# Softmax probabilities of a decoder layer's cross-attention: transposes and exponentials by PSUM bank instead of by bank pair, with the order of the work around them changed

## The chip, the cores and the metric

One Trainium2 chip, eight of its cores. Every core runs the same program on an eighth of the batch and exchanges nothing with the others. The metric is the device time in microseconds (us) of the slowest core. A core has TensorE (PE, matrix products; its weight loads are listed as PEld), VectorE (DVE), ScalarE (ACT), GpSimd (POOL) and SyncE (SP, which issues most DMAs). Each engine runs its own instructions in the order in which they are written, and waits on semaphores for the others.

## The reference

A decoder layer with three residual steps, each followed by a layer norm without weights. All is float32.

```
x = layernorm(x + retention(x))        # 16 heads of 16, xpos rotation, decay, per-head norm, silu gate, W_O
x = layernorm(x + cross(x, ctx))       # 32 query heads of 8, 8 key/value groups, softmax over 64 positions
x = layernorm(x + ffn(x))              # 256 -> 1024 -> 256, exact gelu, ternary weights:
                                       # w_q = sign(w) * (|w| >= 0.7 * mean(|w|))
# cross(q, c):
score = einsum('bhqd,bhkd->bhqk', qh, kh) / sqrt(8)
attn  = softmax(score)
out   = einsum('bhqk,bhkd->bhqd', attn, vh)  @ Wfc.T + bfc
```

There are 64 sequences of 64 tokens with 256 features, so 8 sequences or 512 tokens for a core.

## The kernel before, in words

A core's 512 tokens are two blocks n = 0, 1 of 256 tokens, and each block is two token tiles t = 0, 1 of 128. Every engine's program is a list of calls of small functions, written out by hand: this list sets the order of the work, and semaphores (`S[...]`) join the engines. `done`, `tile_done` and `part_done` are waits for a step of a block, of a tile and of a quarter or half tile.

PSUM has eight banks: `big` (four), `pair0` (two) and `pair1` (two).

Cross-attention of a tile (n, t): `cross_scores` (TensorE) writes the scores of all 32 heads to the four banks of `big`. Then, for each half (16 heads), VectorE does `softmax_max` and `softmax_shift` (score minus maximum, to `e_sb`, which lies in heads_a), TensorE `prob_transposes` (eight 128x128 transposes, L483, to both banks of `pair0`) and ScalarE `exponent` (one exponential over both banks, L771, to `pT`, which lies in heads_b). `prob_values` (L504, 64 small products) multiplies them with the values, a column of ones giving the sums; `weight_inverses` and `normalize` (VectorE) divide, `mixed_transposes` and `mixed_out` turn the result, and `cross_out` (L526) is the output product. `e_sb[n]` and `pT[n]` belong to a block, so its two tiles share them:

```
if t == 1:
    tile_done(eng, "pv", n, 0)      # exponent: pT[n] is free when tile 0's product is done
```

The norm of step k is `norm_sum`, `norm_stats`, `norm_moments`, `norm_eps` (VectorE), `norm_rstd` (GpSimd, a power) and `norm_apply` (VectorE). The normalised rows of step 2 are transposed (`x2_transposes`) and split in a high part T_hi (`high_part`, ScalarE, L635) and a low part T_lo (`low_part`, VectorE, L878), since products here are made of two rounded parts each. `feed_forward(n, u)` (L547) does a quarter u of the 1024 hidden features into bank u of `big`; `gelu` (L785) and `gelu_high` on ScalarE and `gelu_low` on GpSimd (L1225) make the parts h_hi and h_lo of block 0; for block 1 VectorE makes both (`second_high`, `second_low`). `hidden_out` (L563) is the second product.

The ternary weights need the mean size of w1 and of w2: `weight_sizes` (VectorE) sums both over the columns, and `weight_means` (TensorE, one product with a constant matrix) over the partitions; `second_sizes` (ScalarE) also replaces w2 by its absolute value, and `second_mask` compares it with the threshold.

## Time and profile before

| | us |
|---|---|
| three timed runs | 120.37, 121.69, 122.77; median 121.69 |
| profiled execution | 119.55 |
| span of its slowest core (core 1), first to last instruction | 117.2 |
| spans of all cores | 113.0 to 117.2 |
| busy in the span: PE, DVE, ACT, POOL | 90.4, 78.7, 53.5, 37.4 |

How rows are read: a table by stretches gives the stretch (us from the start), its length, then for PE, PEld, DVE, ACT and POOL the busy us with the number of instructions, then the TensorE clock granted as a share of 2.4 GHz (0.50 is the low level of 1.2 GHz), the busy share of the DMA engines and GB/s. A timeline row gives the start, the time until its instructions ended, engine, line, output and inputs, their number, and in brackets the idle time of the engine before it and what ended it.

The span leaves out what lies before the first and after the last instruction, here 119.55 - 117.2 = 2.35 us. Busy time is a sum over the whole span; which engine the end waits for changes from stretch to stretch.

### The profile page before, as it was taken

To read this page: it belongs to the slowest core of one execution; us is meant where nothing else is said; L and a number is where in the kernel's file an instruction comes from. 1 tells how busy PE (TensorE), PEld (TensorE's weight loads), DVE (VectorE), ACT (ScalarE), POOL (GpSimd) and SP (SyncE) were. 2 spreads that over 40 slices of the span, in tenths; PEclk is the share of its full clock that TensorE was granted. 3 is DMA by queue.
4 is the path that set the end of the run, shared out by engine and by line. 5 is a ranking of instruction groups with operands and counts; after the bars stand their busy time and mean duration, and the time that the engine had idled before them with its cause. 6 is when DMAs were issued, how large, how long until landed. Compare 5 with 4: busy or idle time off the path is not lost.

```text
span 117.2 us, 2879 instructions; the slowest of 8 cores (113.0 to 117.2 us)
## 1 busy us (share of the span) xinstructions
PE 90.4 (77%) x1207; PEld 79.5 (68%) x1207; DVE 78.7 (67%) x145; ACT 53.5 (46%) x90; POOL 37.4 (32%) x49
## 2 busy tenths in 40 slices
PE   0099989469999897949996978851999974979920
PEld 0199979358698795825985947751999863969910
DVE  4359779998953899997978999732020144177962
ACT  4342096954739783479625051156405550208200
POOL 8601520700300440994000059300040729502021
PEclk9999999968999999999999999999555799599998
DMA  3998999991000000000000000000000000000022
GB/s 88 241 260 273 306 286 322 228 292 66 6 0 6 3 3 6 0 0 0 0 6 0 6 0 0 6 0 0 0 0 0 6 0 0 0 0 0 0 89 89
DMA packets 7179, 7.58 MB, mean 65 GB/s; under 512 B 1536, under 2 KB 6272, under 8 KB 7168
## 3 DMA queue, kind: packets, MB, share of 16 engines
q1 hardware_dynamic: 6752, 7.02, 20.9%
q10 hardware_dynamic: 416, 0.39, 1.0%
q8 instruction: 9, 0.15, 0.5%
q14 instruction: 2, 0.02, 0.1%
HBM read 6.89 MB, written 0.52 MB: 63 GB/s over the span
## 4 chain that ended last, share of the span: by engine, by line
PE 50%; DVE 16%; ACT 11%; POOL 9%; issue 8%; DMA 3%; POOLq 0%; DVEq 0%; ACTq 0%
PE pair L504 8%; PE big L547 8%; PE pair L483 6%; PE big L302 6%; PE pair L563 6%; ACT heads_b L771 5%; PE pair L368 4%; POOL w1q L1200 4%; PE pair L302 4%; DMA xT_in<-in_xt 3%; POOL rstd L1192 3%; PE pair L289 2%; POOL w_lo L1225 2%; PE pair L526 2%; DVE T_lo L878 2%
## 5 line engine op out<-in xcount | busy, mean ns | idle before, releaser
L771 ACT ACTIVATE heads_b<-pair 128x1024 f32<-128x1024 f32 x8 | 8.2, 1024 | 15.9 <-PE pair L483 10.9
L785 ACT ACTIVATE q_par<-big,b_sb 128x256 f32<-128x256 f32 x16 | 6.7, 471 | 14.0 <-PE big L547 13.0
L1192 POOL TENSOR_TENSOR rstd<-rstd,minus_half 128x1 f32<-128x1 f32 x12 | 6.6, 561 | 19.9 <-DVE rstd L979 19.9
L995 DVE TENSOR_REDUCE e_max<-big 128x16 f32<-128x1024 f32 x8 | 9.7, 1216 | 1.5 <-PE big L463 1.5
L547 PE MATMUL big<-T_hi,w1q 128*128 128x256 f32 x32 | 8.2, 342 | 3.1 <-DVE T_lo L878 3.1
L504 PEld LDWEIGHTS pair<-vx_bd,heads_b 128*64 128x64 f32 x256 | 9.4, 160 | 1.7 <-issue 1.6
L504 PE MATMUL pair<-vx_bd,heads_b 128*64 128x18 f32 x256 | 9.7, 227 | 1.0 <-ACT heads_b L771 1.0
L1225 POOL TENSOR_TENSOR w_lo<-q_par,w_hi 128x512 fp32r<-128x512 f32 x4 | 5.1, 1270 | 16.3 <-ACT w_hi L635 16.3
L1003 DVE TENSOR_TENSOR heads_a<-big,e_max 128x1024 f32<-128x1024 f32 x8 | 9.8, 1223 | 0.2
L483 PE MATMUL pair<-ident,heads_a 128*128 128x128 f32 x64 | 8.7, 278 | 1.3 <-ACT heads_b L771 1.2
L483 PEld LDWEIGHTS pair<-ident,heads_a 128*128 128x128 f32 x64 | 6.9, 141 | 3.2 <-ACT heads_b L771 2.3
L1210 POOL TENSOR_TENSOR w2q<-w2q,w_ge 128x512 fp32r<-128x512 f32 x4 | 4.5, 1156 | 14.3 <-DVE w_ge L1034 14.3
L547 PE MATMUL big<-T_lo,w1q 128*128 128x256 f32 x32 | 7.8, 333 | 0.9 <-DVE T_lo L878 0.9
L547 PEld LDWEIGHTS big<-T_hi,w1q 128*128 128x128 f32 x32 | 6.2, 232 | 3.4 <-DVE T_lo L878 3.3
L563 PE MATMUL pair<-w2q,w_hi 128*128 128x256 f32 x32 | 6.8, 316 | 1.6 <-POOL w_lo L1225 1.6
L302 PE MATMUL big<-T_hi,w_hi 128*128 128x256 f32 x8 | 2.6, 432 | 5.6 <-ACT w_hi L635 5.6
L547 PEld LDWEIGHTS big<-T_lo,w1q 128*128 128x128 f32 x32 | 6.2, 235 | 1.1 <-DVE T_lo L878 1.1
L368 PE MATMUL pair<-heads_a,v_kx 128*32 128x64 f32 x256 | 4.8, 222 | 2.6 <-issue 1.9
L563 PEld LDWEIGHTS pair<-w2q,w_hi 128*128 128x128 f32 x32 | 5.5, 223 | 1.8 <-POOL w_lo L1225 1.8
L563 PE MATMUL pair<-w2q,w_lo 128*128 128x256 f32 x32 | 6.5, 308 | 0.0
L368 PEld LDWEIGHTS pair<-heads_a,v_kx 128*32 128x32 f32 x256 | 4.0, 110 | 3.5 <-issue 2.6
L1200 POOL TENSOR_TENSOR w1q<-w_ge,w_le 128x512 fp32r<-128x512 bf16 x4 | 4.5, 1157 | 4.4 <-DVE w_le L1030 4.4
(136 smaller groups left out, 234.5 us busy)
## 6 DMA issues: line engine op xcount, KB each, us to landing
w_raw<-in_w SPq DMA_DIRECT2D x2, 1024.0 KB, 12.0
xT_in<-in_xt SPq DMA_DIRECT2D x2, 256.0 KB, 4.7
decay<-in_c_decay SPq DMA_DIRECT2D x1, 512.0 KB, 7.7
cT_in<-in_ct SPq DMA_DIRECT2D x2, 256.0 KB, 6.9
x_in<-in_x SPq DMA_DIRECT2D x2, 256.0 KB, 11.0
out<-x_b SPq DMA_DIRECT2D x3, 128.0 KB, 1.8
heads_a<-in_wqk ACTq DMA_DIRECT2D x1, 256.0 KB, 4.0
heads_a<-in_wqk SPq DMA_DIRECT2D x1, 256.0 KB, 5.3
```

The lines of the kernel that those rows point to most:

```text
L302: mm = eng.matmul(o[:, oc, :], a[:, w, kc, cols], b[:, kc, :], start=(u == 0 and kc == 0), stop=(u == 2 and kc == KC - 1))
L368: mm = eng.matmul(banks[n][1][32 * r:32 * r + 32, c, t * P + b * SEQ:t * P + (b + 1) * SEQ], v_par[n][:, par, b, t, c * P + 32 * r:c * P + ...
L483: mm = eng.transpose(banks[0][r][:, q // 2, q % 2 * P:(q % 2 + 1) * P], flat[:, at:at + P], ident[:, :])
L504: mm = eng.matmul(pv_heads[n][t][b * SEQ:(b + 1) * SEQ, head:head + 2, :] .rearrange("p h e -> p (h e)"), pT[n][:, r, c, jj, b * SEQ:(b + ...
L547: mm = eng.matmul(big[:, u, oc, :], w1q[:, kc, fc * P:(fc + 1) * P], a[n][:, kc, :], start=(a is T_hi and kc == 0), stop=(a is T_lo and kc ...
L563: mm = eng.matmul(banks[n][t][:, 0, :], a[:, fc, t * P:(t + 1) * P], w2q[:, fc, :], start=(fc == 0 and a is h_hi), stop=(fc == FC - 1 and ...
L771: eng.activation(pT[n][:, 2 * half:2 * half + 2, :, :, :].rearrange("p r a b c -> p (r a b c)"), pairs[0][:, :, :, :].rearrange("p r a b - ...
L995: eng.tensor_reduce(e_max[n][:, heads], score_rows(half), AX.X, ALU.max).then_inc(S["xm"], 1)
L1003: eng.tensor_tensor(e_sb[n][:, heads, :], score_rows(half), bcast(e_max[n][:, heads], 2, SEQ), ALU.subtract).then_inc(S["xd"], 1)
L1192: eng.tensor_tensor(r, r, minus_half[:, 0:1], ALU.pow).then_inc(S[f"po{k}"], 1)
L1200: mm = eng.tensor_tensor(o[:, cols], w1_ge[:, cols], w1_le[:, cols], ALU.subtract)
L1225: eng.tensor_tensor(h_lo[:, part, :], h_sb[0][:, u % 2, :, :], h_hi[:, part, :], ALU.subtract)\
```

## The change

- Transposes and exponentials of the probabilities go by single banks. Each half is two rows r of eight heads: four transposes to bank r % 2 of `pair0`, then an exponential of 512 columns. Each row has its own semaphore count (`row_done`), and row r waits for the exponential of row r - 2 alone.
- `e_sb` and `pT` belong to the tile's number t and no longer to the block.
- w2's sizes are summed by ScalarE, in the instruction that makes the absolute values. Each weight has its own mean and threshold; that of w2 comes later, into a spare column of `pair1`, and `second_mask` is moved from behind normalize(0, 1) to behind normalize(0, 0).
- h_lo of block 0 is made by VectorE (`first_low`) and no longer by GpSimd.
- `hidden_out(1)` does quarters 0 and 1 for both tiles, then 2 and 3 for tile 0, then for tile 1; the last norm's steps are written tile by tile.
- Several calls change places: `ret_out(0)`, `ctx_keys(1)`, `variances(1)`, `squares(1)`, `gated(1)`, `prob_values(1, 1)`, `mixed_out`, the load of the Gelu table.

The core of the diff:

```diff
+        def row_done(eng, step, n, t, r):
+            eng.wait_ge(S[step], 8 * n + 4 * t + r + 1)
...
             def prob_transposes(n, t, half):
-                if half == 1:
-                    part_done(eng, "xp", n, 2 * t)
-                elif t == 1:
-                    part_done(eng, "xp", n, 1)
-                elif n == 1:
-                    part_done(eng, "xp", 0, 3)
-                else:
+                if n == 0 and t == 0 and half == 0:
                     done(eng, "vbd", 0)
                 part_done(eng, "xd", n, 2 * t + half)
-                flat = e_sb[n].rearrange("p h s -> p (h s)")
-                for r in range(2):
+                flat = e_sb[t].rearrange("p h s -> p (h s)")
+                for r in (2 * half, 2 * half + 1):
+                    if r >= 2:
+                        row_done(eng, "xp", n, t, r - 2)
+                    elif t == 1:
+                        row_done(eng, "xp", n, 0, r + 2)
+                    elif n == 1:
+                        row_done(eng, "xp", 0, 1, r + 2)
                     for q in range(4):
...
-                mm.then_inc(S["xt"], 1)
+                    mm.then_inc(S["xt"], 1)
...
             def exponent(n, t, half):
-                part_done(eng, "xt", n, 2 * t + half)
-                if t == 1:
-                    tile_done(eng, "pv", n, 0)
-                eng.activation(pT[n][:, 2 * half:2 * half + 2, :, :, :].rearrange("p r a b c -> p (r a b c)"),
-                               pairs[0][:, :, :, :].rearrange("p r a b -> p (r a b)"), ACT.Exp,
-                               scale=float(XD) ** -0.5).then_inc(S["xp"], 1)
+                if n == 1:
+                    tile_done(eng, "pv", 0, t)
+                for r in (2 * half, 2 * half + 1):
+                    row_done(eng, "xt", n, t, r)
+                    eng.activation(pT[t][:, r, :, :, :].rearrange("p a b c -> p (a b c)"),
+                                   banks[0][r % 2].rearrange("p a b -> p (a b)"), ACT.Exp,
+                                   scale=float(XD) ** -0.5).then_inc(S["xp"], 1)
...
-                eng.activation(w2_raw, w2_raw, ACT.Abs).then_inc(S["w_size"], 1)
+                eng.activation(w2_raw, w2_raw, ACT.Abs, accum_out=abs_sum[:, 1:2]).then_inc(S["w_size"], 1)
...
+                early = [(u, t, a) for u in (0, 1) for a in parts for t in tiles]
                 for u, t, a in ([(u, t, a) for t in tiles for u in quarters for a in parts] if n == 0 else
-                                [(u, t, a) for u in quarters for a in parts for t in tiles]):
+                                early + [(u, t, a) for t in tiles for u in (2, 3) for a in parts]):
```

How the lists change. Names are those of the program's buffers, with the block's number; a row is one kind of instruction and its count.

TensorE, from the transposes of the first half of tile (1, 1) to the first feed-forward quarter. heads_a is e_sb, heads_b is pT, x_in0 the normalised rows of block 0, o_q the divided result. Before:

```order
L483 MATMUL pair0<-ident,heads_a1 128x128 x8
L504 MATMUL pair1<-vx_bd,heads_b1 64x18 x32
L483 MATMUL pair0<-ident,heads_a1 128x128 x8
L279 MATMUL pair1<-ident,x_in0 128x128 x4
L515 MATMUL pair1<-ident,o_q1 128x128 x2
L547 MATMUL big<-T_hi0,w1q 128x256 x2
L547 MATMUL big<-T_lo0,w1q 128x256 x2
L547 MATMUL big<-T_hi0,w1q 128x256 x2
L547 MATMUL big<-T_lo0,w1q 128x256 x2
```

And now:

```order
L488 MATMUL pair0<-ident,heads_a1 128x128 x8
L511 MATMUL pair1<-vx_bd,heads_b0 64x18 x32
L488 MATMUL pair0<-ident,heads_a1 128x128 x8
L284 MATMUL pair1<-ident,x_in0 128x128 x4
L522 MATMUL pair1<-ident,o_q1 128x128 x2
L511 MATMUL pair1<-vx_bd,heads_b1 64x18 x32
L554 MATMUL big<-T_hi0,w1q 128x256 x2
L554 MATMUL big<-T_lo0,w1q 128x256 x2
L554 MATMUL big<-T_hi0,w1q 128x256 x2
```

The product of probabilities and values of tile (1, 1) (L504 before, L511 now) has moved ahead of the first feed-forward quarter, and tile (1, 0) now reads heads_b0 where (1, 1) reads heads_b1.

ScalarE, from the last exponentials to the second Gelu. T_hi0 is the high part of x2, gate_w1 the turned attention result of block 1, q_par0 the Gelu's output and w_hi its high part. Before:

```order
L771 ACTIVATE heads_b1<-pair0 128x1024 x2
L842 ACT_TABLE_LOAD
L635 ACTIVATE T_hi0<-pair1 128x512
L635 ACTIVATE gate_w1<-pair1 128x256
L785 ACTIVATE q_par0<-big,b1_sb 128x256 x2
L635 ACTIVATE w_hi<-q_par0 128x512
L785 ACTIVATE q_par0<-big,b1_sb 128x256 x2
L635 ACTIVATE w_hi<-q_par0 128x512
L635 ACTIVATE gate_w1<-pair1 128x256
```

And now:

```order
L779 ACTIVATE heads_b1<-pair0 128x512 x4
L643 ACTIVATE T_hi0<-pair1 128x512
L851 ACT_TABLE_LOAD
L643 ACTIVATE gate_w1<-pair1 128x256
L793 ACTIVATE q_par0<-big,b1_sb 128x256 x2
L643 ACTIVATE gate_w1<-pair1 128x256
L643 ACTIVATE w_hi<-q_par0 128x512
L793 ACTIVATE q_par0<-big,b1_sb 128x256 x2
L643 ACTIVATE w_hi<-q_par0 128x512
L793 ACTIVATE q_par0<-big,b1_sb 128x256 x2
```

The copy to T_hi0 has moved ahead of the table load, and the second copy to gate_w1 ahead of the first high part.

VectorE, from the epsilons of block 0's second norm (rstd) to the sums of block 1's (x_in1). Before:

```order
L979 TENSOR_SCALAR rstd<-bn2 128x1 x2
L1009 RECIPROCAL o_rec1<-pair1 128x32
L1013 TENSOR_TENSOR o_q1<-pair1,o_rec1 128x256
L986 TENSOR_SCALAR x_in0<-x_in0,bn2,rstd 128x256 x2
L878 TENSOR_TENSOR T_lo0<-pair1,T_hi0 128x512
L1009 RECIPROCAL o_rec1<-pair1 128x32
L1013 TENSOR_TENSOR o_q1<-pair1,o_rec1 128x256
L967 TENSOR_TENSOR x_in1<-pair1,x1_b1 128x256 x2
L971 BN_STATS bn6<-x_in1 128x6 x2
L975 BN_AGGR bn2<-bn6 128x2 x2
L979 TENSOR_SCALAR rstd<-bn2 128x1 x2
L986 TENSOR_SCALAR x_in1<-x_in1,bn2,rstd 128x256 x2
```

And now:

```order
L987 TENSOR_SCALAR rstd<-bn2 128x1 x2
L1011 TENSOR_TENSOR heads_a1<-big,e_max1 128x1024
L994 TENSOR_SCALAR x_in0<-x_in0,bn2,rstd 128x256 x2
L1017 RECIPROCAL o_rec1<-pair1 128x32
L1021 TENSOR_TENSOR o_q1<-pair1,o_rec1 128x256
L886 TENSOR_TENSOR T_lo0<-pair1,T_hi0 128x512
L1017 RECIPROCAL o_rec1<-pair1 128x32
L1021 TENSOR_TENSOR o_q1<-pair1,o_rec1 128x256
L1051 TENSOR_TENSOR w_lo<-q_par0,w_hi 128x512 x2
L975 TENSOR_TENSOR x_in1<-pair1,x1_b1 128x256
L1051 TENSOR_TENSOR w_lo<-q_par0,w_hi 128x512
L975 TENSOR_TENSOR x_in1<-pair1,x1_b1 128x256
```

The last shift (heads_a1) now stands behind the epsilons of x_in0, the normalising of x_in0 ahead of o_q1, and low parts (w_lo from q_par0; a fourth comes later) stand between the sums of block 1.

## Rows read from the trace of the kernel before

**Rows 1.** The page's head.
```profile
span 117.2 us, 2879 instructions; the slowest of 8 cores (113.0 to 117.2 us)
```

**Rows 2.** Table by stretches, core 1; us, busy time (instructions), clock, DMA.
```profile
54.10:60.60 6.50, 6.50 (x124) 5.73 (x124) 5.83 (x7) 3.37 (x3) 0.38 (x1) 1.00 0.01 3
...
67.10:78.60 11.50, 8.99 (x137) 7.50 (x136) 9.39 (x18) 3.96 (x5) 5.56 (x6) 1.00 0.01 1
78.60:81.70 3.10, 0.01 (x2) 0.01 (x1) 0.69 (x1) 2.56 (x4) 0.00 (x0) 1.00 0.00 0
81.70:94.40 12.70, 12.70 (x106) 11.93 (x107) 1.94 (x6) 4.68 (x10) 3.82 (x3) 0.60 0.01 1
94.40:103.00 8.60, 6.35 (x38) 5.71 (x37) 2.40 (x9) 2.07 (x4) 5.10 (x7) 0.80 0.00 0
```

**Rows 3.** Timeline of ScalarE; start, duration, line, what, idle before.
```profile
75.78 1.02 ACT L771 ACTIVATE heads_b<-pair 128x1024 f32<-128x1024 f32 x1 [5.07 <-PE pair L504]
...
79.03 1.28 ACT L842 ACT_TABLE_LOAD   x1
80.32 0.60 ACT L635 ACTIVATE T_hi<-pair 128x512 fp32r<-128x512 f32 x1
```

**Rows 4.** Timeline of VectorE, tile loop and after.
```profile
67.35 1.28 DVE L1034 TENSOR_SCALAR w_ge<-w_raw,thr 128x2048 bf16<-128x2048 f32 x1
68.55 1.22 DVE L995 TENSOR_REDUCE e_max<-big 128x16 f32<-128x1024 f32 x1
...
72.19 1.23 DVE L1003 TENSOR_TENSOR heads_a<-big,e_max 128x1024 f32<-128x1024 f32 x1
73.33 0.75 DVE L967 TENSOR_TENSOR x_in<-pair,x_b 128x256 f32<-128x256 f32 x2
...
76.45 0.72 DVE L986 TENSOR_SCALAR x_in<-x_in,bn,rstd 128x256 f32<-128x256 f32 x2
80.95 0.69 DVE L878 TENSOR_TENSOR T_lo<-pair,T_hi 128x512 fp32r<-128x512 f32 x1 [3.77 <-ACT T_hi L635]
```

**Rows 5.** Timeline of TensorE, tile loop and after.
```profile
57.62 2.05 PE L504 MATMUL pair<-vx_bd,heads_b 128*64 128x18 f32 x64
59.59 1.09 PE L483 MATMUL pair<-ident,heads_a 128*128 128x128 f32 x8
60.62 1.12 PE L463 MATMUL big<-v_kx,gate 32*64 32x256 f32 x32
...
67.10 1.12 PE L463 MATMUL big<-v_kx,gate 32*64 32x256 f32 x32
...
70.86 1.97 PE L526 MATMUL pair<-wfc_sb,gate_w 128*128 128x256 f32 x8 [1.26 <-ACT gate_w L635]
...
83.38 3.61 PE L504 MATMUL pair<-vx_bd,heads_b 128*64 128x18 f32 x64
```

**Rows 6.** Timeline of VectorE, block 0's y_g.
```profile
33.91 0.69 DVE L944 TENSOR_TENSOR y_g<-y_g,gate 128x512 f32<-128x512 f32 x1
```

**Rows 7.** Chain that ended last, in order of time; start, duration, what.
```profile
81.70 1.75 PE big L547 x8
...
96.25 1.26 POOL w_lo L1225
...
104.30 3.86 PE big L547 x30
```

**Rows 8.** Costliest groups of instructions: the Gelu.
```profile
L785 ACT ACTIVATE q_par<-big,b_sb 128x256 f32<-128x256 f32 x16 | 6.7, 471 | 14.0 <-PE big L547 13.0
```

**Rows 9.** Timeline of TensorE, second half of the feed-forward.
```profile
97.57 0.50 PE L563 MATMUL pair<-w2q,w_hi 128*128 128x256 f32 x2 [1.56 <-POOL w_lo L1225]
...
104.30 0.51 PE L547 MATMUL big<-T_lo,w1q 128*128 128x256 f32 x2 [0.87 <-DVE T_lo L878]
```

**Rows 10.** Timeline of VectorE, last norm.
```profile
111.79 0.76 DVE L967 TENSOR_TENSOR x_b<-pair,x 128x256 f32<-128x256 f32 x2 [0.54 <-PE pair L563]
```

**Rows 11.** Table by stretches of core 5.
```profile
78.00:80.00 2.00, 2.00 (x11) 1.79 (x9) 0.00 (x0) 1.03 (x2) 0.00 (x0) 0.50 0.00 0
```

More of the change, by code:

```diff
@@ L193, in build @@
                      for bank in pair] for pair in pv_bank]
-        mean_spot = big[:, 3, :, 0]
+        mean_spot = [big[:, 3, 0, 0:1], banks[1][0][:, 1, 254:255]]
         norm1_bank = [banks[0][0], banks[1][1]]
@@ L404, in ctx_values, with weight_means @@
                 mm.then_inc(S["vx_ps"], 1)
-            def weight_means():
+            def weight_means(k):
                 eng.wait_ge(S["w_zero"], 1)
-                eng.wait_ge(S["w_abs"], 2)
-                eng.matmul(mean_spot, all_mean[:, :], abs_sum[:, :], start=True, stop=True)\
+                done(eng, ("w_abs", "w_size")[k], 0)
+                eng.matmul(mean_spot[k], all_mean[:, :], abs_sum[:, k:k + 1], start=True, stop=True)\
                    .then_inc(S["w_abs_all"], 1)
@@ L497, in prob_values @@
                     done(eng, "x2Tl", 0)
-                part_done(eng, "xp", n, 2 * t + 1)
+                row_done(eng, "xp", n, t, 3)
+                if n == 0 and t == 0:
+                    weight_means(1)
                 for c in range(KC):
@@ L1000, in softmax_shift @@
                 part_done(eng, "xm", n, 2 * t + half)
-                if t == 1:
-                    part_done(eng, "xt", n, half)
-                eng.tensor_tensor(e_sb[n][:, heads, :], score_rows(half), bcast(e_max[n][:, heads], 2, SEQ),
+                if n == 1:
+                    row_done(eng, "xt", 0, t, 2 * half + 1)
+                eng.tensor_tensor(e_sb[t][:, heads, :], score_rows(half), bcast(e_max[n][:, heads], 2, SEQ),
                                   ALU.subtract).then_inc(S["xd"], 1)
@@ L1032, in second_mask, with first_low @@
             def second_mask():
-                done(eng, "w_size", 0)
+                done(eng, "w_thr", 1)
                 eng.tensor_scalar(w2_ge, w2_raw, thr[:, 1:2], None, ALU.is_ge).then_inc(S["w2_mask"], 1)
+            def first_low(u):
+                part = slice(2 * u, 2 * u + 2)
+                part_done(eng, "hh", 0, u)
+                eng.tensor_tensor(h_lo[:, part, :], h_sb[0][:, u % 2, :, :], h_hi[:, part, :], ALU.subtract)\
+                   .then_inc(S["hs"], 1)
             def second_high(u):
@@ L1111, in _ @@
             weight_inverses(0, 0)
+            second_threshold()
             normalize(0, 0)
+            second_mask()
             softmax_max(1, 0, 0)
@@ L1138, in _ @@
             normalize(1, 1)
+            first_low(0)
+            first_low(1)
             norm_sum(1, 2, 0)
+            first_low(2)
             norm_sum(1, 2, 1)
@@ L1146, in _ @@
             norm_eps(1, 2, 1)
+            first_low(3)
             norm_apply(1, 2, 0)
```

75 lines of the change are left out of this document (33 added, 42 removed).

## The prediction

> **What bounds the kernel now.** I read the page's head first, then the table by stretches, then the chain of waits, and last the timeline of each engine where the change moves something. The profiled execution took 119.55 us, 2.35 more than the 117.2 us span [rows 1], and the three timed runs have a median of 121.69. I make the sum against the profiled execution and then take it off the median.
>
> The stretches [rows 2] split the attention loop and what follows. From 54.1 to 60.6 TensorE is busy all the time (6.50 of 6.50) and from 67.1 to 78.6 for 8.99 of 11.50. From 78.6 to 81.7 it does nothing. From 81.7 to 94.4 it is busy all the time, but at a granted clock of 0.60, and from 94.4 to 103.0 it works 6.35 of 8.60 at 0.80. So the weak places are the hole before the first feed-forward product and what the hole does to the clock, not the transposes as such.
>
> The hole is a chain in the ScalarE rows [rows 3]: the exponential at 75.78 waited 5.07 us for the attention product of the tile before, because both token tiles of a block share one pT buffer; the table load follows at 79.03 (1.28 us), the copy to T_hi at 80.32. Only then come T_lo on VectorE (80.95, after an idle 3.77) and the first product at 81.70 [rows 4, 7].
>
> **The tile loop: pipelining by banks.** Before, eight transposes (1.09 us) and one exponential of 1024 columns (1.02) take turns [rows 3, 5]. The 512-column activation nearest to the new ones takes 0.60 (the T_hi copy) [rows 3]. Two of them cost 1.20 if they stood alone, and not less than the 1.02 of the single one, so ScalarE pays 0 to 0.2 us for each of eight pairs, 0 to 1.5 us in all; I take 0.1 each. It is hidden: ScalarE is the engine that waits here. In return the second group of four transposes runs under the first exponential, so transposes and exponentials of a tile end some 0.5 us earlier per half, and the product of probabilities and values, which waited for the last exponential, could start up to 1 us earlier per tile.
>
> How much of this reaches the end? VectorE answers. Per tile it does two maxima and two shifts of 1.22 to 1.23 each, so 4.9 us, and small operations between them; and no maximum of the next tile can start until the last shift is done and the new scores (1.12 us of TensorE) exist [rows 4, 5]. That is 4 x 1.22 + 1.12 + 0.1, about 6.1 us per tile against the 6.5 between the score products at 60.62 and 67.10. The change also puts the second mask (1.28) at an earlier tile, where the single bank of means also adds 0.3 us to TensorE ahead of the first product of values. Walking it tile by tile: shift of (0,1) ends at 60.3; TensorE, 0.3 later because of the mean, does the scores of (1,0) at 61.1; the mask runs until 62.5; four VectorE operations until 67.4; the scores of (1,1) from 67.45 to 68.5; the maximum of (1,1) at 68.55. Before, that maximum began at 68.55 too [rows 4]. So up to here the headline idea is worth **0** (bounds -0.4 and +0.5: the waiting of 0.36 per tile that goes, and the mean with the mask that come).
>
> The earlier reorderings are worth about nothing too. Sending block 0's output product ahead of ret_values(1,1) makes TensorE wait for the end of y_g at 34.60, where it would be free at 34.3 (+0.3) [rows 6], and saves the two short waits for x1 later; ScalarE's logarithm for block 1 moves behind TensorE's context keys to about 40.6, and with the exponential behind it the T_hi copy comes about 0.3 later. The products of block 0's queries wait for nothing else, so I take +0.1, bounds -0.3 and +0.5. Taking the absolute sum of w2 off VectorE (a 2048-column reduction) changes nothing: VectorE then waited for the scores anyway.
>
> **After the loop.** Here the change pays. With a pT of its own the exponentials of (1,1) no longer wait for the product of (1,0), and the moments of block 0's norm stand ahead of the last shift. From 68.55: maximum, shift, maximum to 72.2; sums, statistics and epsilon 1.9 (as from 73.33 before [rows 4]) to 74.1; last shift to 75.3, under which GpSimd takes the powers; normalised rows at 76.05 (before: 76.45 + 0.72 = 77.17). TensorE takes the last eight transposes at 75.35, the transposes of x2 by 76.9. ScalarE's last row of exponentials ends at 77.05, and T_hi follows at once, to 77.6, since the table load now stands behind it; T_lo to 78.35. Before, T_lo ended at 81.65. That is **3.3 us** earlier. The price: the product of values of (1,1) is put ahead of the first feed-forward quarter and also needs T_lo to be done (its bank held x2's transposes), so the quarter starts at 78.35 + 2.05 = 80.4, against 81.70.
>
> Now the block from there. Before it took 12.7 us at clock 0.60 and held the product of values (3.61 at the low clock, 2.05 at the full), four quarters of eight matmuls (1.75 for the first, low; 30 of them took 3.86 at the full clock, so about 1.0), two transposes 0.4 and an output product 1.97 [rows 2, 5, 7]. At the full clock and with the product of values ahead of it, 80.4 + 4 x 0.97 + 0.35 + 1.8 gives 86.4 for the end of the fourth quarter, where before it was 94.4: **-8.0**. Of this 3.3 is the shorter hole, the rest is the clock and small waits. ScalarE just keeps up: a pair of Gelu and a high copy are about 1.5 us per quarter (16 Gelu of 471 ns on average [rows 8]), from 81.4 to 87.8.
>
> The low parts go from GpSimd (1.26 each [rows 7]) to VectorE (0.69 for such a subtraction, the T_lo row). Before, TensorE waited 1.56 us for the last of them and started again at 97.57 [rows 9]. Now the last low part waits on VectorE behind sums and moments of block 1 and ends near 89.3, so TensorE still idles about 1.5 us. What goes is GpSimd's queue ahead of the powers of block 1: sums, powers and normalising end at 90.0, and with the second half of the product the stretch from the fourth quarter's end to the start of block 1's feed-forward is 5.9 us instead of 8.6: **-2.7**. The 0.87 us wait for T_lo behind the first two matmuls [rows 9] goes too, because T_lo is done at 91.7 and TensorE comes at 92.3: **-0.9**.
>
> **The end.** The last product now finishes token tile 0 some 1 us before tile 1, and its sum, statistics and epsilon run while TensorE is still at tile 1. Before, both sums started together at 111.79 after the last matmul [rows 10]. One sum, one statistics and one epsilon, about 0.85 us, leave the tail: **-0.85**.
>
> Sum at the full clock: +0.1 - 8.0 - 2.7 - 0.9 - 0.85 = -12.4.
>
> **The clock.** On core 1 the low level (1.2 GHz) was granted from just after the hole to about 92. What remains of idle time in the new order is 0.5 us before 75.35, 1.2 us before 78.35, and 1.5 us before 89.3. Core 5 was already at 0.50 from 78 to 80 [rows 11], behind a wait of the size of the second (1.2 us, ahead of its last transposes), and long before its own hole. The time is that of the slowest of eight cores, so I expect that at least one of them falls at about 78, under the product of values and the first quarters. At the low clock the product costs 3.61 - 2.05 = 1.56 more and a quarter 0.75 more: **+2.3** for the product and one quarter, which is my value; 0 if none falls, and +4.6 if the product and all quarters run low. Forecast: -12.4 + 2.3 = -10.1, so 107.1 us of span, 109.5 in such an execution, and 121.69 - 10.1 = **111.6 us** for the median.
>
> A rule against this change stands in the Trainium skill, "TensorE: Matmul & The Clock Gate", under "A second HAM failure mode: psum-queue depth-cycling": a TensorE that cycles through PSUM banks idles so often for moments that its clock swings between the levels. Rows 2 show full clock in the loop of before, with waits of whole exponentials; by the rule the new loop would lose what the third rival below gives.
>
> **The rivals.**
> (1) No core falls at 78: 121.69 - 12.4 = 109.3. For it: before, waits of 1.2 us at 70.9 [rows 5] left the clock full. Chance 0.2.
> (2) The slowest core falls for the product and all quarters, and again in the 1.5 us wait at 88 (half of 4 us of products more): +4.6 to +6.5, so 113.9 to 115.8. For it: the clock stayed at 0.60 over 12.7 us before. Chance 0.2.
> (3) The other side: by finer waits the clock falls already in the loop from 54.1 to 78.6. Its TensorE work there is about 21 us, and the product of values shows a factor of 1.76 between the clocks, so if all of it ran low it would cost 0.76 x 21 = 16 us less the 3.5 us of idle time that it would fill, +12.5, with the +4.6 after it: 121.69 - 12.4 + 17.1 = 126.4. It decides from about 17 us of TensorE work at the low clock. Against it: the full clock in those rows with longer waits. Chance 0.03.
> (4) The change doesn't do what it says: rows of exponentials and transposes still alternate, T_lo comes at 81 and the clock falls as before, so only the end and GpSimd's queue count: -2.7 - 0.85 = -3.6, so 118.1, up to 120 if VectorE's extra work eats part of it. Chance 0.07.
>
> **How the numbers follow.** The forecast has 0.5, and its own range is 110.3 to 113.2 (half of either clock cost). With (1) and (2) it is 0.9; the range takes in both and the loop's bounds: **108.3 to 116.0**. What two measurements of this kernel can tell from no change is about 2%, or 2.4 us. Faster than 119.3: 0.5 + 0.2 + 0.2 and a third of (4), and the little that lies between (2) and (4): 0.93. Within 2%: 0.04. Slower: 0.03.
>
> **What would show it.** Right: VectorE nearly without idle time from 61 to 75 and the maximum of (1,1) at about 68.5; the T_hi copy of x2 ahead of the table load, near 77; the first quarter at 80.4, ending the fourth before 89; a single hole of 1 to 2 us before the last part of the first output product; one sum of the last block starting 1 us before the other. Wrong: the first quarter after 81, or a clock under 0.8 from 80 to 90 on most cores (then rival 2), or under 1.0 between 54 and 76 (then rival 3).

## The result, and the profile after

The changed kernel takes 112.94 us in the median (112.87 to 113.32, four runs) against 121.44 (120.37 to 122.77), a ratio of 0.934 with a 95% interval of 0.924 to 0.943: 8.5 us less. The forecast was 10.1 less, 111.6 us. In some runs one half of the chip had a lower clock or the time lay well above the kernel's fastest; all medians, and the ratios to the kernel before, are those of the other runs, and a ratio is given where there were enough of them.

The experiments below were measured in three groups, each beside the kernel before and none beside the changed kernel itself, so a difference of one or two microseconds to 112.94 is weak evidence; they are compared mainly by stretches within their traces.

The page's head and the list of cores for the changed kernel (its slowest core is core 5):

```profile
span 110.9 us, 2892 instructions; the slowest of 8 cores (106.0 to 110.9 us)
...
PE 88.7 (80%) x1209; PEld 77.9 (70%) x1209; DVE 79.0 (71%) x149; ACT 54.3 (49%) x99; POOL 33.2 (30%) x45
```

```profile
core 1: 107.1 us, clock 0.972
...
core 5: 110.9 us, clock 0.926
```

The table by stretches of core 5, with the columns of [rows 2]: one tile of the loop, from the last score product to the last product of values, from there to block 0's second product (L571), from there to block 1's feed-forward, and that to TensorE's end:

```profile
62.70:68.90 6.20, 5.45 (x115) 4.50 (x114) 6.13 (x7) 2.61 (x6) 4.51 (x4) 1.00 0.01 3
68.90:80.30 11.40, 9.56 (x136) 8.19 (x136) 9.15 (x19) 5.70 (x11) 2.48 (x4) 0.87 0.01 1
80.30:91.40 11.10, 11.08 (x106) 10.83 (x107) 2.50 (x5) 5.13 (x12) 0.00 (x0) 0.67 0.01 1
91.40:98.00 6.60, 5.16 (x39) 4.38 (x38) 4.54 (x13) 2.32 (x5) 3.01 (x4) 1.00 0.00 0
98.00:106.00 8.00, 7.96 (x66) 7.66 (x64) 7.20 (x20) 3.36 (x8) 1.29 (x2) 1.00 0.04 14
```

Against [rows 2] the idle 3.1 us have shrunk to about one, the block that took 12.7 us at a clock of 0.60 takes 11.1 at 0.67 and now contains the product of values from its start, and the second product's stretch went from 8.6 to 6.6. VectorE is busy for 6.13 of the 6.20 us from 62.7 to 68.9.

ScalarE's timeline after the loop, where [rows 3] stood:

```profile
77.46 1.22 ACT L779 ACTIVATE heads_b<-pair 128x512 f32<-128x512 f32 x2 [2.81 <-PE pair L488]
78.94 0.60 ACT L643 ACTIVATE T_hi<-pair 128x512 fp32r<-128x512 f32 x1 [0.26 <-PE pair L284]
79.56 1.28 ACT L851 ACT_TABLE_LOAD   x1
```

T_hi follows the last exponentials and the transposes of x2; the table load is behind it. VectorE, against [rows 4]:

```profile
62.83 1.28 DVE L1046 TENSOR_SCALAR w_ge<-w_raw,thr 128x2048 bf16<-128x2048 f32 x1
64.02 1.22 DVE L1003 TENSOR_REDUCE e_max<-big 128x16 f32<-128x1024 f32 x1
...
70.17 1.22 DVE L1003 TENSOR_REDUCE e_max<-big 128x16 f32<-128x1024 f32 x1 [0.56 <-PE big L468]
...
75.43 1.23 DVE L1011 TENSOR_TENSOR heads_a<-big,e_max 128x1024 f32<-128x1024 f32 x1
...
79.57 0.69 DVE L886 TENSOR_TENSOR T_lo<-pair,T_hi 128x512 fp32r<-128x512 f32 x1 [1.55 <-ACT T_hi L643]
```

The mask (L1046) stands where the scores of (1,0) are waited for, the last shift (L1011) runs under GpSimd's powers, and T_lo starts 9.4 us after block 1's last tile's first maximum (70.17), where it was 12.4 before. TensorE, against [rows 5, 9]:

```profile
76.71 1.34 PE L488 MATMUL pair<-ident,heads_a 128*128 128x128 f32 x8 [0.83 <-DVE heads_a L1011]
...
80.32 3.61 PE L511 MATMUL pair<-vx_bd,heads_b 128*64 128x18 f32 x64 [0.99 <-DVE T_lo L886]
...
94.43 0.51 PE L571 MATMUL pair<-w2q,w_hi 128*128 128x256 f32 x2 [1.25 <-DVE w_lo L1051]
```

Its last eight transposes wait 0.83 us for a shift, not for an exponential, and run low themselves (1.34 instead of 1.09); then there are 0.99 us of hole, the product of values at the low clock (3.61), and later 1.25 us for the last low part. On the six cores whose transposes ran at the full clock the hole is 1.30 us; core 1:

```profile
78.21 2.05 PE L511 MATMUL pair<-vx_bd,heads_b 128*64 128x18 f32 x64 [1.30 <-DVE T_lo L886]
```

In the kernel before, core 1, the last eight transposes did wait for an exponential:

```profile
76.86 1.09 PE L483 MATMUL pair<-ident,heads_a 128*128 128x128 f32 x8 [1.18 <-ACT heads_b L771]
```

To set kernels side by side I use the same stretches of all eight cores, between instructions of their timelines. "Loop" is from the first score product to the first maximum of tile (1, 1); then to the first feed-forward quarter; to block 0's second product; to block 1's feed-forward; to TensorE's end; to the last normalising. Median of eight cores, in brackets the lowest:

| us | loop | to quarter | to 2nd product | to block 1's | to TensorE's end | tail |
|---|---|---|---|---|---|---|
| before | 23.06 | 13.15 (13.15) | 11.57 (11.18) | 7.20 (7.19) | 8.97 | 3.08 |
| after | 22.80 | 11.63 (11.63) | 7.39 (7.30) | 6.58 (5.56) | 7.97 | 2.76 |
| difference | -0.26 | -1.52 | -4.18 | -0.62 | -1.00 | -0.32 |

The differences sum to -7.9; the median core's whole way from the first score product to the last normalising is 67.55 us before and 59.14 after, 8.4 less. Ahead of the loop, from the first context keys to the first score product, the change costs +0.39 (12.82 before, 13.21 after).

### The profile page after: what moved, and what is told of

Same layout as the page of the kernel before. It is cut to its first block, busy times and chain, and to the rows that moved or that the text cites. A ratio compares the mean times of both kernels' runs of the same rounds, so it can differ in the third digit from the quotient of the medians.

```text
span 110.9 us, 2892 instructions; the slowest of 8 cores (106.0 to 110.9 us)
## 1 busy us (share of the span) xinstructions
PE 88.7 (80%) x1209; PEld 77.9 (70%) x1209; DVE 79.0 (71%) x149; ACT 54.3 (49%) x99; POOL 33.2 (30%) x45
## 4 chain that ended last, share of the span: by engine, by line
PE 35%; DVE 31%; issue 11%; ACT 8%; POOL 7%; DMA 5%; POOLq 1%; ACTq 0%; DVEq 0%
PE big L307 6%; DVE e_max L1003 6%; DVE heads_a L1011 6%; DMA heads_a<-in_wqk 5%; PE big L554 4%; POOL w1q L1222 4%; PE pair L373 3%; PE pair L511 3%; ACT q_par L793 3%; POOL rstd L1214 3%; PE pair L307 3%; PE pair L388 2%; ACT w_hi L643 2%; PE big L468 2%; PE pair L430 2%
## 5 line engine op out<-in xcount | busy, mean ns | idle before, releaser
L1214 POOL TENSOR_TENSOR rstd<-rstd,minus_half 128x1 f32<-128x1 f32 x12 | 7.4, 630 | 36.3 <-DVE rstd L987 36.3
L779 ACT ACTIVATE heads_b<-pair 128x512 f32<-128x512 f32 x16 | 8.8, 595 | 11.3 <-PE pair L488 11.2
L511 PEld LDWEIGHTS pair<-vx_bd,heads_b 128*64 128x64 f32 x256 | 9.4, 160 | 2.4 <-DVE T_lo L886 1.4
L511 PE MATMUL pair<-vx_bd,heads_b 128*64 128x18 f32 x256 | 9.7, 227 | 1.6 <-DVE T_lo L886 1.0
L1011 DVE TENSOR_TENSOR heads_a<-big,e_max 128x1024 f32<-128x1024 f32 x8 | 9.8, 1224 | 0.2
L571 PE MATMUL pair<-w2q,w_hi 128*128 128x256 f32 x32 | 6.4, 291 | 1.2 <-DVE w_lo L1051 1.2
L554 PE MATMUL big<-T_lo,w1q 128*128 128x256 f32 x32 | 7.3, 315 | 0.0
L307 PEld LDWEIGHTS big<-T_hi,w_hi 128*128 128x128 f32 x8 | 2.1, 325 | 6.7 <-issue 6.7
L1051 DVE TENSOR_TENSOR w_lo<-q_par,w_hi 128x512 fp32r<-128x512 f32 x4 | 2.8, 689 | 5.2 <-ACT w_hi L643 5.2
L571 PE MATMUL pair<-w2q,w_lo 128*128 128x256 f32 x32 | 6.2, 285 | 0.0
L571 PEld LDWEIGHTS pair<-w2q,w_hi 128*128 128x128 f32 x32 | 4.8, 190 | 1.6 <-DVE w_lo L1051 1.5
```

What stands on the lines that cost most here:

```text
L307: mm = eng.matmul(o[:, oc, :], a[:, w, kc, cols], b[:, kc, :], start=(u == 0 and kc == 0), stop=(u == 2 and kc == KC - 1))
L511: mm = eng.matmul(pv_heads[n][t][b * SEQ:(b + 1) * SEQ, head:head + 2, :] .rearrange("p h e -> p (h e)"), pT[t][:, r, c, jj, b * SEQ:(b + ...
L554: mm = eng.matmul(big[:, u, oc, :], w1q[:, kc, fc * P:(fc + 1) * P], a[n][:, kc, :], start=(a is T_hi and kc == 0), stop=(a is T_lo and kc ...
L571: mm = eng.matmul(banks[n][t][:, 0, :], a[:, fc, t * P:(t + 1) * P], w2q[:, fc, :], start=(fc == 0 and a is h_hi), stop=(fc == FC - 1 and ...
L779: eng.activation(pT[t][:, r, :, :, :].rearrange("p a b c -> p (a b c)"), banks[0][r % 2].rearrange("p a b -> p (a b)"), ACT.Exp, scale=flo ...
L1011: eng.tensor_tensor(e_sb[t][:, heads, :], score_rows(half), bcast(e_max[n][:, heads], 2, SEQ), ALU.subtract).then_inc(S["xd"], 1)
```

## The experiments

**What the single banks are worth, both ways.** First the rows put back into pairs in the changed kernel:

```diff
-                for r in (2 * half, 2 * half + 1):
-                    row_done(eng, "xt", n, t, r)
-                    eng.activation(pT[t][:, r, ...], banks[0][r % 2], ACT.Exp, ...).then_inc(S["xp"], 1)
+                row_done(eng, "xt", n, t, 2 * half + 1)
+                eng.activation(pT[t][:, 2 * half:2 * half + 2, ...], pairs[0], ACT.Exp, ...).then_inc(S["xp"], 2)
```

(The transposes of a half then wait for both rows of exponentials of the half before.)

> The changed kernel with transposes and exponentials in pairs of banks again, all else as changed. Theory A (VectorE bounds the attention loop, the gain comes from the order after it): the last exponential of 1024 columns ends about 0.4 us later than the second of two rows, so 0.3 to 0.8 us slower than the changed kernel, 113.3 to 113.8 us, and the start of block 1's last maximum does not move against the first score product by more than 0.3 us. Theory B (the single banks themselves bring the gain): at least 3 us slower, 116 us or more.

Measured: 114.8 us. The loop took 23.33 (+0.53), the stretch to the quarter 12.09 in its best core (+0.46) and 12.89 in the median, since five cores and not three lost time to the low clock there. Theory B falls. Theory A is nearer, but too small in both of its numbers: the loop moved by 0.53 and not by at most 0.3, and the time was forecast at 113.3 to 113.8. At the full clock the rows are worth 1.0 us in this order, half of it in the loop; from the first score product to the last normalising the median is 60.96 against 59.14, 1.8 more, the rest being the clock. The rows alone, in the kernel before:

```diff
-                for r in range(2):          # prob_transposes: eight transposes, one count
+                for r in (2 * half, 2 * half + 1):
+                    if r >= 2:
+                        row_done(eng, "xp", n, t, r - 2)
...
-                eng.activation(pT[n][:, 2 * half:2 * half + 2, ...], pairs[0], ACT.Exp, ...)
+                for r in (2 * half, 2 * half + 1):
+                    row_done(eng, "xt", n, t, r)
+                    eng.activation(pT[n][:, r, ...], banks[0][r % 2], ACT.Exp, ...)
```

> The kernel before with nothing but rows: four transposes and a 512-column exponential at a time, buffers still by block. Theory A: the last exponential ends 0.9 us earlier, the loop not at all, so about 120.5 us (120 to 121) against 121.4. Theory B: most of the gain, 117 us or less.

Measured: 120.6 us, against 119.8 for the kernel before measured beside it, which is a single run: no gain to be told. But the reason is not that nothing moved. The loop is the same to the hundredth (23.06), as VectorE sets it. The quarter starts 11.58 us after it instead of 13.15, so 1.57 earlier, more than my 0.9: besides 0.6 to 0.7 of overlap at the very end, the output product of block 0 came 0.84 sooner. Then it is given back: the stretch to the second product took 12.52 (before 11.57), and the next 8.42 (before 7.20). The hole was still there (2.74 us), and so was the low clock behind it; TensorE on core 1 of that kernel:

```profile
80.96 0.50 PE L551 MATMUL big<-T_hi,w1q 128*128 128x256 f32 x2 [2.74 <-DVE T_lo L883]
...
82.11 2.79 PE L508 MATMUL pair<-vx_bd,heads_b 128*64 128x18 f32 x64
...
99.40 0.63 PE L567 MATMUL pair<-w2q,w_hi 128*128 128x256 f32 x2
```

Steps of 0.43 us for two matmuls at 99.40 instead of 0.24: a second low stretch, in the second product, which in the kernel before only cores 1 and 2 had. From the first score product to the last normalising the median is 67.6 us in both kernels.

**The buffers by tile.** e_sb and pT by block again, in the changed kernel:

```diff
-                if n == 1:
-                    tile_done(eng, "pv", 0, t)
+                if t == 1:
+                    tile_done(eng, "pv", n, 0)
```

(and `e_sb[n]`, `pT[n]` for `[t]`.)

> The changed kernel with e_sb and pT by block again, so that the exponentials of (1,1) wait for the product of values of (1,0). Theory A with the changed trace (the last eight transposes wait for the shift on VectorE, not for an exponential): 0 to 0.3 us slower, about 113.1 us. Theory C, as the prediction's words had it (the shared pT made the hole): 1 us or more slower, 114 us or more.

Measured: 111.8 us, with the medians of all stretches as in the changed kernel (22.81, 11.63, 7.38, 6.57). The exponentials did wait; it cost nothing. ScalarE and TensorE of its core 1:

```profile
74.36 1.09 ACT L779 ACTIVATE heads_b<-pair 128x512 f32<-128x512 f32 x2 [3.94 <-PE pair L511]
75.90 1.08 ACT L779 ACTIVATE heads_b<-pair 128x512 f32<-128x512 f32 x2 [0.45 <-PE pair L488]
```

```profile
75.15 1.09 PE L488 MATMUL pair<-ident,heads_a 128*128 128x128 f32 x8 [0.83 <-DVE heads_a L1011]
```

The last transposes still start with VectorE's shift, 0.83 us after TensorE came free. Theory C, the words of my prediction on the hole, falls for the new order. For the old order it stays open: there the last transposes waited 1.18 us for an exponential, which had itself waited 5.07 us for the product of values, and no run has buffers by tile in the old order. The difference of 1 us in the time to the changed kernel's 112.94, with equal stretches, shows how far times differ that were not measured side by side.

**The table load** ahead of T_hi again:

```diff
-            high_part("x2T", 0)
             eng.preload_act_table_set("gelu_and_others")
+            high_part("x2T", 0)
```

> The changed kernel with the Gelu table loaded ahead of the copy to T_hi again. Theory A: the load is 1.28 us in front of T_hi, T_lo and the product of values, so 1.3 us slower by itself, and the hole of 1.0 us becomes 2.3, so that more cores have the low clock under the product of values: 1.3 to 4 us slower, 114.3 to 117 us. Rival (the hole is covered by something else that ends later): under 0.5 us slower.

Measured: 113.8 us; the stretch to the quarter took 14.11 instead of 11.63, at best 13.33. The hole became 2.72 where it had been 1.30; core 0:

```profile
79.76 2.33 PE L511 MATMUL pair<-vx_bd,heads_b 128*64 128x18 f32 x64 [2.72 <-DVE T_lo L886]
82.02 0.80 PE L554 MATMUL big<-T_hi,w1q 128*128 128x256 f32 x2
```

So +1.7 in the best core, of which 1.4 are the longer hole (the load takes 1.28) and 0.3 the clock under the product of values, and +2.5 in the median, the rest again the clock. From the first score product to the last normalising it is +2.4 (61.52 against 59.14). This is the largest single piece that I could take out.

**The product of values behind the first quarter again:**

```diff
-            prob_values(1, 1)
             feed_forward(0, 0)
+            prob_values(1, 1)
```

> The changed kernel with the first feed-forward quarter ahead of the product of values of (1,1) again; ScalarE's and VectorE's lists as changed. The quarter then starts 2.05 us (or 3.6 at the low clock) earlier and the block from there to the second product is longer by the same. Theory A: the sum of both, from block 1's last maximum to the second product, stays at 19.0 us within 0.3, because the first high part waits for the transposes behind the second quarter either way, so 112.5 to 113.3 us. Rival (this exchange is part of the gain, since the quarter's eight matmuls stood under the hole's low clock): 1 us or more slower, and a lower mean clock on most cores.

Measured: 112.5 us. The two stretches together took 20.76 instead of 19.02 in the median, but 17.69 on cores 1 and 2, which had no low clock there; the kernel with its hole filled (below) has 17.49. So at the full clock the exchange is worth 0.2 us, as theory A reasons, but its sum of 19.0 was met on no core. The six cores with a low clock lost more than in the changed kernel, gave 1.1 back in the next stretch (5.46), and are 0.6 us later at block 1's feed-forward in the median (26.21 against 25.60). One trace of each, whose cores spread from 24.3 to 28.5, does not settle whether this 0.6 is of the exchange, so the rival is not ruled out.

**The early calls back:**

```diff
-            ret_out(0)
             ret_values(1, 1)
-            ctx_keys(1)
+            ret_out(0)
             variances(1)
+            ctx_keys(1)
```

(and `squares(1)`, `gated(1)` at their old places.)

> The changed kernel with the order of block 1's variances, context keys, ret_out(0), squares(1) and gated(1) as before. The stretch from the first context keys to the first score product took 12.82 us before and 13.21 in the changed kernel (the slowest cores of both). Theory A: these calls cost that 0.4 us, so the stretch falls to 12.8 and the time by 0.4, to 112.5 us. Rival (the 0.4 is from where the core's clock or loads stood): no change in the stretch within 0.1.

Measured: 111.0 us. The stretch from the first context keys to the first score product is 12.81 to 12.83 on all eight cores, as before, against 13.21: theory A, to 0.01 us. The loop also lost 0.1 (22.70). The other 1.4 us of the time are in none of the stretches (from the first score product to the last normalising the median is 59.27 against 59.14); cores differ by some us in when they reach that first product.

**The hole filled with zeros:**

```diff
             mixed_transposes(1, 0)
+            keep_warm(big[:, 3, :, :], 5)
             prob_values(1, 1)
```

> The changed kernel with five products of zeros (512 columns, into a bank of big that is free) in the hole of 1.0 us ahead of the last product of values. They take 1.07 us at the full clock, so 0.1 us of delay. Theory A (what is left of the hole lets the clock fall, which costs 1.5 us on six cores and 3 to 4 on the slowest): fewer low stretches at 76 to 86 us, most cores at 5.9 us from the first quarter to the second product instead of 7.4, and 110.5 to 112 us. Rival (the clock falls by the small attention products or the transposes, not by the hole): clocks as in the changed kernel and 113.0 to 113.4 us.

Measured: 110.9 us (ratio 0.919, 0.902 to 0.936). On all eight cores the stretch to the second product is 5.86 to 5.88 instead of 7.39. It is so on all 24 cores of the three kernels with this hole filled, and on 4 of 40 in the five that leave it as in the changed kernel (by block, early calls back, low parts on GpSimd, end as before, and the changed kernel itself). So the low clock there came from the hole. But the low stretches moved, both ways. On four cores (0, 4, 5 and 6) the clock already fell at 74.6 to 75.9 us, at the last transposes, where the changed kernel has it on cores 3 and 5, and the stretch to the quarter took 12.95 instead of 11.63. And the next stretch grew from 6.58 to 7.73: on five cores the clock fell behind the next hole. From the first score product to the last normalising the cores now take 57.6 to 60.5 us instead of 58.9 to 61.4, but the median is 59.8 against 59.1, so this filling alone is no shown gain; the ratio's interval overlaps that of the changed kernel (0.924 to 0.943). Core 5:

```profile
78.87 2.05 PE L511 MATMUL pair<-vx_bd,heads_b 128*64 128x18 f32 x64
80.84 0.50 PE L554 MATMUL big<-T_hi,w1q 128*128 128x256 f32 x2
...
89.74 0.50 PE L571 MATMUL pair<-w2q,w_hi 128*128 128x256 f32 x2 [1.26 <-DVE w_lo L1052]
...
93.23 0.63 PE L571 MATMUL pair<-w2q,w_lo 128*128 128x256 f32 x2
```

The product of values takes 2.05 and not 3.61, the early low stretch of this core having ended before it; at 93.23 two matmuls step 0.43 again.

**The low parts of block 0 on GpSimd again:**

```diff
+            first_low(0)            # GpSimd, ahead of norm_rstd(1, 2, ...); gone from VectorE
+            first_low(1)
+            first_low(2)
+            first_low(3)
             norm_rstd(1, 2, 0)
```

> The changed kernel with the four low parts of block 0 on GpSimd again, behind block 0's bias sum and ahead of block 1's powers. The prediction's step (GpSimd's queue ahead of the powers was worth most of 2.7 us): the stretch from the second product's start to block 1's feed-forward grows from 6.6 to 8 us or more, 114.5 us or more. Theory A from the changed trace (the last high part ends at 93.2, a low part of 1.27 us on GpSimd at 94.5 as now on VectorE, the powers 1.1 us after it): the stretch grows by 0.3 to 0.6 us, 113.2 to 113.7 us.

Measured: 112.2 us, the stretch from the second product to block 1's feed-forward 7.15 instead of 6.58 in the median, and 6.90 to 6.91 on the three cores at the full clock: +0.3, theory A for the stretch. Its time of 113.2 to 113.7 was not met, the one measured lying under the changed kernel's. TensorE waits for two low parts there instead of one; core 4:

```profile
92.94 0.51 PE L571 MATMUL pair<-w2q,w_hi 128*128 128x256 f32 x2 [0.73 <-POOL w_lo L1238]
...
94.34 0.51 PE L571 MATMUL pair<-w2q,w_hi 128*128 128x256 f32 x2 [0.66 <-POOL w_lo L1238]
```

The prediction's step, most of 2.7, falls.

**The end as before:**

```diff
-                                early + [(u, t, a) for t in tiles for u in (2, 3) for a in parts]):
+                                [(u, t, a) for u in quarters for a in parts for t in tiles]):
```

(and both tiles' norm steps in pairs.)

> The changed kernel with the second product of block 1 and its norm ordered as before (both tiles to the end together). The prediction's step: the tail, from TensorE's last matmul to the last normalising, gets 0.85 us longer. Theory A from the changed trace (2.76 against 3.08): 0.3 us longer, too little for the times, 112.9 to 113.5 us, because tile 0's four steps on VectorE are still running when tile 1 is ready and the last power waits for them. The stretch of block 1's feed-forward and second product, 7.97 now and 8.97 before, stays at 7.97 if the 1 us is the wait for T_lo.

Measured: 112.1 us; the tail 3.08 instead of 2.76, but the product ahead of it 7.83 instead of 7.97. So the new end is worth 0.18 us.

**The kernel before, with its hole filled:**

```diff
             mixed_transposes(1, 0)
+            keep_warm(big[:, 3, :, :], 14)
             feed_forward(0, 0)
```

> The kernel before with 14 products of zeros (3.0 us at the full clock) in its hole of 3.1 us ahead of the first feed-forward quarter, nothing else. Theory A (the hole costs by the clock after it): from the first quarter to the second product 8.0 to 8.3 us instead of 11.6, the start of the quarter unchanged within 0.2, and 117.5 to 119.5 us against 122; part of the gain may be lost to a later low stretch in the second product's wait. Rival (the low clock comes from the small products of values in this block): 11 us or more there and no faster.

Measured: 118.5 us (ratio 0.976, 0.950 to 1.003). The quarter starts as before (13.24 against 13.15), the stretch to the second product is 9.12 (9.11 to 9.21) instead of 11.57; the small products of values are in it, at the full clock, so the rival falls. Theory A had 8.0 to 8.3 there; TensorE is busy for 8.09 of the 9.00 us below and waits 0.84 us for the output product's input. Of these 2.45 us, 1.3 go again in the next stretch (8.54 against 7.20). Its core 5, from the quarter on and then in the second product:

```profile
82.00:91.00 9.00, 8.09 (x102) 6.49 (x101) 1.47 (x3) 5.45 (x13) 2.29 (x2) 1.00 0.01 2
91.00:100.00 9.00, 6.75 (x41) 5.96 (x41) 3.56 (x11) 2.65 (x5) 6.63 (x9) 0.87 0.00 0
```

**All holes filled**, with the early calls back:

```diff
             prob_values(1, 0)
+            tile_done(eng, "a2", 0, 1)
+            keep_warm(banks[1][1], 3)
             prob_transposes(1, 1, 1)
...
             mixed_transposes(1, 0)
+            keep_warm(big[:, 3, :, :], 5)
             prob_values(1, 1)
...
+                    if n == 0 and u == 3 and t == 0 and a is h_hi:      # hidden_out
+                        keep_warm(big[:, 0, :, :], 5)
```

> The changed kernel with the early calls back in the order of before, and products of zeros in all three holes: three ahead of the last transposes, five ahead of the last product of values, five ahead of the last part of the second product. Theory A (the clock is what is left to gain, and filling one hole only moved the low stretch to the next): 5.9 us from first quarter to second product and 6.6 to 6.8 from there to block 1's feed-forward on all cores, 109 to 110.5 us. Rival (some low stretch appears elsewhere, at the first transposes or in the loop): 110.8 to 112 us.

Measured: 110.15 us (109.74 to 111.2, ratio 0.909, 0.895 to 0.924), with 11.63, 5.87, 6.58 and 7.97 on all eight cores within 0.03. Theory A. What is low besides is the tail, where TensorE has nothing to do, a stretch at 24 to 37 us on five cores, and on core 2 one in the loop (24.24 instead of 22.70), which is what the rival names, but on one core.

**The third hole filled with work**, the rest as in the kernel with all holes filled:

```diff
-            hidden_out(0, (0,))
+            hidden_out(0, (0, 1, 2))        # quarters, both tiles
+            hidden_out(0, (3,))
             x2_transposes(1)
-            hidden_out(0, (1,))
+            keep_warm(big[:, 0, :, :], 3)
             feed_forward(1, 0)
```

> As the kernel with zeros in all holes, but the third hole is filled with work: the second product of block 0 does quarters 0 to 2 of both tiles before quarter 3 of either, then the transposes of x2 and three products of zeros. Theory A: block 1's feed-forward starts about 5.9 us after the second product instead of 6.6 (x2's transposes end at 4.8, T_hi and T_lo 1.3 later), so 0.6 us less than with zeros alone, 108.5 to 110 us. Rival (the norm of block 1 on VectorE and GpSimd bounds this stretch, or the wait for T_lo comes back): 6.5 us or more there.

Measured: 108.89 us (108.43 to 109.56, ratio 0.898, 0.882 to 0.915), the fastest kernel of all. Block 1's feed-forward starts 5.52 us after the second product instead of 6.58, less than the 5.9 of theory A, and TensorE's end comes 8.55 after it instead of 7.97: T_lo is waited for again, 0.22 us; what the other 0.36 is, I did not take apart. So 0.5 us are kept. Its core 2:

```profile
76.00:82.00 6.00, 5.62 (x86) 4.16 (x86) 2.77 (x7) 3.24 (x5) 1.97 (x4) 1.00 0.00 0
82.00:92.00 10.00, 9.91 (x76) 9.53 (x76) 5.92 (x17) 5.93 (x13) 1.58 (x2) 1.00 0.01 2
92.00:100.00 8.00, 7.69 (x59) 6.81 (x59) 6.42 (x18) 3.96 (x9) 2.55 (x4) 1.00 0.00 0
```

```profile
79.86 2.05 PE L511 MATMUL pair<-vx_bd,heads_b 128*64 128x18 f32 x64 [0.22 <-DVE T_lo L890]
...
93.95 0.51 PE L554 MATMUL big<-T_lo,w1q 128*128 128x256 f32 x2 [0.22 <-DVE T_lo L890]
```

TensorE is at the full clock through all of it, and busy 9.91 of 10.00 us in the block that was 12.7 long.

## Why the prediction was right, and where it was off

The direction, the size within a fifth and the place (what stands behind the loop, and the clock) were right. In the medians of the stretches the terms sum to -7.5 where -10.1 were forecast, and 2.1 of the missing 2.6 are one term, GpSimd's queue. Step by step:

- **The loop gives nothing.** Forecast 0, measured -0.26. VectorE sets it: rows alone in the old order change it by 0.00. Inside the change they are worth 0.53 (undone); that they carry the later mean and mask there is my reading, and no run shows it. Two rows of exponentials took 1.08 us against 1.02 for the pair, so the price was 0.06 and not 0.1. Behind the loop the rows were worth more than the 0.9 I gave them when I tried them alone: 1.57 us in the kernel before.
- **The hole.** Forecast: T_lo 3.3 us earlier, the quarter 1.3. Measured: the quarter 1.52 earlier in the median, T_lo 3.0 earlier on core 5, whose transposes already ran low, and 3.5 on core 1 (8.91 us after the same maximum against 12.40). The working was right for the table load (+1.7 by itself on the best core). It was wrong where it credited the separate pT: the kernel with pT by block has the same stretches. The new order on VectorE, with the last shift behind the sums and the normalising ahead of the division, shows in the rows, but no run takes it out by itself.
- **The block at the low clock.** Forecast -8.0 at the full clock, with +2.3 for a fall on the slowest core. The two stretches to the second product together changed by -5.7 in their medians, which is the forecast -8.0 + 2.3, but not by its parts. Core 5 fell at 77.4 us as forecast, with 3.61 us for the product of values, and then had two low quarters where I took one; core 3 did the same, and both lost some 3.7 us to the clock. The other cores fell later, at 79.5 to 81.4, about the end of the product of values, which I had not seen: five of them lost 1.5 us and core 7 3.0 (17.50 at the full clock, 19.02 and 20.5 measured). And the 12.7 us from which I started were core 1's; the median of that stretch was 11.57. That these errors met at -5.7 is luck. The filled hole removes the low stretch behind it on all cores. Of the three waits that I expected to remain, 0.5, 1.2 and 1.5 us, the traces show 0.83, 1.30 (0.99 on cores 3 and 5) and 1.26 (0.94 on core 7).
- **GpSimd's queue.** This is the step that failed: forecast -2.7 for the stretch behind the second product, measured -0.62 in the median and -2.0 against core 1. I had read the 8.6 us of core 1, where 1.4 were a second fall of the clock (six of the other cores had 7.2), behind the waits of this stretch; [rows 2] showed it as a clock of 0.80. With the low parts back on GpSimd 0.3 of the 0.6 return; no run isolates the other 0.3.
- **The wait for T_lo.** Forecast -0.9, measured -1.0 with the new end, whose order costs 0.14 in this stretch.
- **The tail.** Forecast -0.85, measured -0.32, and net 0.18 when undone. I counted as saved all that tile 0's steps took; but they now end when tile 1 is ready, and tile 1's own steps on VectorE still follow. The rows:

```profile
105.04 0.42 DVE L975 TENSOR_TENSOR x_b<-pair,x 128x256 f32<-128x256 f32 x1
...
106.26 0.43 DVE L975 TENSOR_TENSOR x_b<-pair,x 128x256 f32<-128x256 f32 x1
...
108.31 0.41 DVE L994 TENSOR_SCALAR x_b<-x_b,bn,rstd 128x256 f32<-128x256 f32 x1 [0.44 <-POOL rstd L1214]
```

- **Ahead of the loop.** Forecast +0.1, measured +0.39, from the early calls alone.
- **The rival by banks.** A low clock in the loop shows as a length of 24.2 to 24.5 us. It came on few cores of either kind: 6 of 88 in the kernels with rows, 3 of 24 in those with pairs. The rule of the Trainium skill ("TensorE: Matmul & The Clock Gate", "A second HAM failure mode: psum-queue depth-cycling"), by which the cycling of banks makes the clock swing, the traces do not show here: the loop of the changed kernel takes 22.80 to 22.81 us at a granted clock of 1.00 on all eight cores.

By the sum against the slowest cores, 117.2 to 110.9 us is 6.3 less where 10.1 were forecast; by all cores' medians 8 are found. Core 5 started its first score product 1.9 us later than core 1 had (47.36 against 45.49), which is not of the change but for 0.4.

Of the prediction's own signs, the first quarter at 80.4 and the end of the fourth before 89 came on core 1 (80.18 and 87.58); on core 5 the quarter came at 83.86, after the 81 that was to show it wrong, and three of eight cores had a clock under 0.8 from 80 to 90 us, which rival 2 wanted on most. Its own range, 110.3 to 113.2, is called half of either clock cost; half of 2.3 either way gives 110.5 to 112.8, and 112.94 lies just above that.

## What to carry to other kernels

A pipelined pair of engines is worth what the third engine lets through; read which wait ends last before crediting the overlap. When a hole in TensorE's work closes, count its idle time and the matmuls behind it at both clock levels, and look at every other hole, since the low stretch may only move there, to a later or to an earlier one. Read a stretch on all cores before taking its length for the kernel's.

## What the runs showed of the hardware

- A hole of 1.30 us, 0.83 us of waiting shortly before it, was followed by a low clock on six cores of the changed kernel, at a cost of 1.5 us or more; on cores 3 and 5 the clock had fallen before that hole. Five products of zeros in it (1.24 us on core 1) removed the low clock behind it on all eight. A hole does not always bring it: on core 5 of the kernel with pairs one of 1.75 us was followed by the full clock, and so was the one of 1.30 on cores 6 and 7 of the kernel with buffers by block. In the kernel before, the block behind the hole of 3.1 us lost 2.5 us to it in the median.
- In the two kernels with all holes filled the clock was 1.00 on all eight cores from the loop's end to TensorE's end, and each of the four stretches there agreed between the cores to 0.03 us. In all kernels the rest of the spread was in the clock and in when a core reached its first score product (43.4 to 49.5 us).
- In two traces some cores were granted 0.81 from 89 or 90 us on, neither of the two levels of the other rows, and a stretch of 7.96 us took 8.71 there. Core 7 of the kernel with the early calls back:

```profile
92.00:98.00 6.00, 5.97 (x45) 5.72 (x44) 3.76 (x12) 2.28 (x5) 2.50 (x4) 0.81 0.00 0
```

  The Trainium skill ("TensorE: Matmul & The Clock Gate", "Seeing it yourself") names a state of a whole die at 13/16 of the clock, which is 0.81; here cores 6 and 7 show it and cores 4 and 5 of the same die, at 1.00 in those microseconds, do not.
- The sum over columns, taken along in the activation that makes the absolute values, adds an instruction of 0.19 us and no more.
